# Branch prefetch hints moved from the closing section to the middle of the main loop

**Trace summary.** One profiled execution on the slowest core, in us unless ns is written; L12 is line 12 of the kernel. 1 busy time (PEld: TensorE's weight loads), 2 busy tenths in 40 slices (PEclk: granted clock), 3 DMA queues, 4 the chain that ended last, 5 costly groups with the idle time before them and its releaser, 6 DMA issues.

```text
span 208.5 us, 4578 instructions; the slowest of 8 cores (206.5 to 208.5 us)
## 1 busy us (share of the span) xinstructions
PE 194.2 (93%) x1670; PEld 170.5 (82%) x1670; DVE 162.5 (78%) x474; ACT 157.4 (75%) x364; POOL 15.2 (7%) x18
## 2 busy tenths in 40 slices
PE   8198999999999999999999999999999999999940
PEld 8088888888888888888888888888888888888820
DVE  0658999999999999999999999879976660144450
ACT  2859999999999999999999999999592000144430
POOL 1020003003000300300030030003000000000000
PEclk9759999999999999999999999999999999999995
DMA  5999999999999899989998999976000000001110
GB/s 141 306 333 347 305 313 341 321 319 335 346 308 292 300 255 294 299 283 322 313 289 240 314 291 292 251 236 204 0 0 3 2 0 3 0 32 47 53 62 22
DMA packets 7658, 43.86 MB, mean 210 GB/s; under 512 B 848, under 2 KB 1872, under 8 KB 2640
## 3 DMA queue, kind: packets, MB, share of 16 engines
q1 hardware_dynamic: 7632, 43.52, 66.9%
HBM read 42.47 MB, written 1.05 MB: 209 GB/s over the span
## 4 chain that ended last, share of the span: by engine, by line
PE 89%; DMA 4%; ACT 2%; DVE 1%; SPq 1%; issue 0%; DVEq 0%
PE acc L933 27%; PE acc L930 27%; PE acc L931 27%; DMA score_sb<-w_columns_attn 4%; PE acc L965 4%; PE acc L902 2%; PE acc L956 1%; PE acc L894 1%; SPq L348 1%; ACT act_out L429 1%; ACT act_out L423 1%; PE acc L912 1%; DVE mean_T L774 0%; DVE out_rows_sb L784 0%; DVE x_plus L778 0%
## 5 line engine op out<-in xcount | busy, mean ns | idle before, releaser
L933 PE MATMUL acc<-arena 128*128 128x257 f16 x512 | 139.5, 275 | 0.0
L931 PE MATMUL acc<-arena 128*128 128x257 f16 x512 | 139.0, 272 | 0.0
L930 PE MATMUL acc<-arena 128*128 128x257 f16 x512 | 138.7, 272 | 0.0
L681 DVE SCALAR_TENSOR_TENSOR arena<-r_bc,u_word,arena 128x1024 f32<-128x1024 f32 (+1 forms) x65 | 82.1, 1263 | 8.8 <-PE acc L933 8.7
L411 ACT ACTIVATE arena<-arena 128x1024 bf16<-128x1024 int32 x64 | 66.5, 1042 | 0.0
L931 PEld LDWEIGHTS acc<-arena 128*128 128x128 f16 x512 | 49.6, 97 | 8.2
L930 PEld LDWEIGHTS acc<-arena 128*128 128x128 f16 x512 | 50.4, 99 | 6.4
L933 PEld LDWEIGHTS acc<-arena 128*128 128x128 f16 x512 | 49.7, 97 | 6.5
L460 ACT ACTIVATE arena<-arena,value_scale 128x256 f16<-128x256 f32 x64 | 30.2, 494 | 0.1
L669 DVE SCALAR_TENSOR_TENSOR arena<-arena,value_scale 128x256 f16<-128x256 f32 x64 | 29.6, 473 | 0.0
L621 DVE SCALAR_TENSOR_TENSOR dot_out<-arena,wa_bc 128x256 bf16<-128x256 f32 x72 | 27.0, 417 | 3.2 <-ACT wa_bc L465 2.7
(11 more groups left out here) (61 smaller groups left out, 87.6 us busy)
## 6 DMA issues: line engine op xcount, KB each, us to landing
arena<-adj_columns SPq DMA_DIRECT2D x32, 1024.0 KB, 7.8
arena<-x_nodes SPq DMA_DIRECT2D x7, 1024.0 KB, 10.3
x_own<-x_nodes SPq DMA_DIRECT2D x4, 256.0 KB, 5.2
out_rows<-out_rows_sb SPq DMA_DIRECT2D x8, 128.0 KB, 2.0
score_sb<-w_columns_attn SPq DMA_DIRECT2D x1, 258.0 KB, 7.6
w_sb<-w_rows SPq DMA_DIRECT2D x1, 256.0 KB, 12.3
```

The lines of the kernel that those rows point to most:

```text
L681: nc.vector.scalar_tensor_tensor(out=word[:, j % WORD_RING, rows], in0=r_bc[:, rows], scalar=u_word[:, j:j + 1], in1=mask[:, j % MASK_RING ...
L930: nc.tensor.matmul(sums, high, value_high, start=(j == 0), stop=False)
L931: last = nc.tensor.matmul(sums, rest, value_high, start=False, stop=False)
L933: last = nc.tensor.matmul(sums, high, value_rest, start=False, stop=(j == TILES - 1))
```

**Timings so far.**

| what | before |
|---|---|
| time, median of 3 runs | 209.99 us (209.8 to 210.2) |
| the profiled execution's own time | 210.43 us |
| its span on the slowest core | 208.5 us |
| spans of the 8 cores | 206.5 to 208.5 us |
| TensorE busy | 194.2 us (93%) |
| VectorE busy | 162.5 us (78%) |
| ScalarE busy | 157.4 us (75%) |
| end of the last computing instruction, the last rows on VectorE | 202.2 us |

**Task.**

```python
h = jnp.maximum(_layernorm(x, axis=-1), 0.0)
# _L0_gnn_ref(adj, h, W, attn):
h = features @ W
s1 = h @ attn[:256, 0]; s2 = h @ attn[256:, 0]
e = jax.nn.leaky_relu(s1[:, None] + s2[None, :], negative_slope=0.2)
e = jnp.where(adjacency > 0, e, NEG_BIG)
attention = jax.nn.softmax(e, axis=1)
x = x + jax.nn.elu(attention @ h)
```

**Change tried.** The four hint instructions move to an earlier place in their engines' streams: SyncE's and the main loops of ScalarE, VectorE and TensorE get them at about the half of the loop. The branches and all other instructions stay.

```diff
--- before.py
+++ after.py
@@ -352,12 +352,13 @@
             sync.dma_start(w_sb[:, :, :], w_dram).then_inc(w_loaded, 16)
             per_group = GROUP // PAIR
             for m in range(1, PAIRS):
+                if m == PAIRS // 2:
+                    hinted = sync.mark_branch_hint_location()
                 load_adj(m)
 
                 if m % per_group == 1 and 2 <= m // per_group + 1 < GROUPS:
                     load_x(m // per_group + 1)
 
-            hinted = sync.mark_branch_hint_location()
             for t in range(OWN):
                 if t == OWN - 1:
                     flag = load_flag(sync)
@@ -502,6 +503,8 @@
 
             for g in range(GROUPS):
                 n = g + 1
+                if g == GROUPS // 2:
+                    hinted = act.mark_branch_hint_location()
                 for k in range(GROUP):
                     j = g * GROUP + k
                     if g == 0 and k == SCORED_AT:
@@ -542,7 +545,6 @@
                 nc.scalar.activation(exp_part[:, t % 2, :], neg_part[:, t % 2, :], ACT.Exp, scale=-1.0) \
                     .then_inc(exp_part_ready, 1)
 
-            hinted = act.mark_branch_hint_location()
             for t in range(OWN + 1):
                 if t < OWN:
                     mean_of(t)
@@ -727,6 +729,8 @@
             for g in range(GROUPS):
                 n = g + 1
                 more = n < GROUPS
+                if g == GROUPS // 2:
+                    hinted = dve.mark_branch_hint_location()
                 for k in range(GROUP):
                     if more and k == GROUP - 1:
 
@@ -807,7 +811,6 @@
 
             dve.wait_ge(s2_ready, len(PARTS))
             check_scores()
-            hinted = dve.mark_branch_hint_location()
             for t in range(OWN):
                 if t > 0:
                     keep_T(t - 1)
@@ -934,6 +937,8 @@
                 return last
 
             for j in range(TILES - HELD):
+                if j == TILES // 2:
+                    hinted = pe.mark_branch_hint_location()
                 if j == 0:
 
                     pe.wait_ge(first_half_ready, 1)
@@ -978,8 +983,6 @@
             add_held(0, 0, HELD)
             for t in range(1, OWN):
 
-                if t == OWN - 2:
-                    hinted = pe.mark_branch_hint_location()
                 before = HELD_BEFORE_FIRST if t == 1 else HELD_BEFORE
                 add_held(t, 0, before)
                 transpose_means(t - 1)
```

**Effect.** Run time went down by 1.5%.

The changed kernel takes 206.81 us (206.78 to 207.01) against 210.0 us (209.8 to 210.2): the ratio is 0.985, with a 95% interval of 0.9833 to 0.9867. The profiled execution took 207.01 us, and its slowest core has a span of 205.2 us against 208.5 us before.

A forecast was written before the change was run, and what follows sets the result against it. TensorE was taken to bound the main loop without idle time, and VectorE alone the end, by 3.6 us. Less some 0.2 us, 210.0 - 3.4 = 206.6 us; the prediction was 206.7 us, range 206.2 to 210.8 us.

The forecast's parts named there:

- That the end was held by VectorE alone, by 3.6 us, and that the rest of the kernel would not move: Behind the last store: VectorE reaches its closing drain at 208.2 us, TensorE at 204.6; only this 3.6 us can move.
- That VectorE's old hint was lost: At VectorE's last branch: its code is fetched only once the branch is taken, though the hint ran at 171.6 us.
- That it was lost because the sequencer had by then fetched past the branch: VectorE's hint at 171.6 us: if this is why it was lost, an earlier one is kept and saves 3.6 us less 0.2.
- The size: At the kernel's end: 3.6 us less some 0.2 us, so 210.0 - 3.4 = 206.6 us.
- What the prediction read into the instruction queues: Between 175 and 204 us only TensorE-sized blocks come in; four blocks on the other queue come after 204.
- The way to a slower time: Early hints fetched at once, then thrown out; TensorE fetches after the branch or once in the main loop: about 210.8 us.
- VectorE gains and TensorE loses: At the closing branch: both engines then wait side by side, so 210.0 us; chance of within 0.2% in all 0.31.

**Why the prediction was right.**

The main cause of the 3.2 us: VectorE no longer waits, behind its last branch, for the code that the branch leads to. The four engines branch over a long general program to the end of the kernel, where each runs a closing drain, and the kernel ends when all have. The program comes in blocks by DMA. Before, VectorE's closing drain came 3.6 us after TensorE's (208.2 against 204.6 us), since its hint was lost; after, the two are 0.2 us apart (204.94 and 204.76 us).

- **That the end was held by VectorE alone, by 3.6 us, and that the rest of the kernel would not move:** right. The branch is reached at 204.3 us after and 204.2 us before. With the hints of the other three engines moved and VectorE's left in its old place the kernel took 210.12 us, ratio 1.0013; with VectorE's hint alone moved 18 instructions ahead it took 207.13 us, ratio 0.9865.
- **That VectorE's old hint was lost:** right. Without any hint on VectorE the kernel took 209.9 us, ratio 1.0006.
- **That it was lost because the sequencer had by then fetched past the branch:** right in kind, and the runs made it sharper. On VectorE the point of no return is the request for the next block, made about when the engine enters the block of its branch. With VectorE's hint at a place where it ran at 157.4 us, the kernel took 207.13 us; with the same hint nine instructions later, at 165.0 us, it took 209.96 us; the packet that the request brought started at 165.7 us. With 85 small instructions added ahead of the old hint, so that a block began between the hint and its branch, the hint ran later (176.8 us instead of 171.6) and counted: 207.08 us.
- **The size:** 3.4 us were forecast (the 3.6 us that VectorE was late, less 0.2 us) and 3.2 us measured. The sum gave 206.6 us and the forecast was 206.7 us, 0.1 us below the 206.81 us measured.
- **What the prediction read into the instruction queues, that no block for VectorE came from 175 to 204 us and four on its queue came after 204 us:** the counts are right, but they prove less than they seemed to. In the changed kernel too no block comes on that queue from 175 to 204 us, since the hint, by the account above, takes effect at the request behind the packet at 165.9 us; three blocks still come after the branch; and the fourth of the kernel before starts at 208.8 us, when VectorE has already drained. The forecast rested on the time of VectorE's drain, which was enough.
- **The way to a slower time, that early hints would be fetched at once and thrown out by later blocks:** it didn't happen. TensorE's branch took 0.39 us after an early hint at 104.2 us, as it did after a late one, and from the start of the span on its queue carried 14 blocks instead of 15. The block that is gone came at 193.7 us, 1.8 us behind the old late hint, and so looks like one that this hint had asked for. Between 20 and 160 us, where the early hints ran, both kernels have the same 11 and 7 blocks on the two queues, so an early hint seems to start no fetch by itself here, but to change what a later request asks for; what the blocks hold isn't in the traces.
- **The chance left to "VectorE gains and TensorE loses":** this is a real way to lose the gain, as a run with VectorE's early hint and no other showed: TensorE stood in its branch for 4.2 us and the kernel took 210.36 us. In the change itself TensorE's early hint was in use, so it didn't happen.

The Trainium skill, Runtime: NRT & Kernel Launch, section "Instruction fetch mechanics", says that a taken branch whose target isn't among the blocks held has to wait for a DMA of the target. The trace agrees: VectorE's drain came 4.0 us after its branch without a served hint and 0.6 us with one, and TensorE stood in its branch for 4.2 us without one and 0.4 us with one. The same section of the Trainium skill gives blocks of 16 KiB for the engines; in these traces that holds for TensorE's queue alone, and the other queue brings 8 KB at a time (between 20 and 150 us of the kernel before, 10 blocks with 0.16 MB together on TensorE's and 7 with 0.06 MB on the other). The measurement decides: VectorE's last block began 66 instructions ahead of its branch, and the block size sets where such a place can lie.

**What to carry to other kernels.**

On VectorE a hint for a taken branch had to run before the engine asked for the block that follows the block of the branch; distance in instructions or microseconds didn't help as such, and 85 added instructions turned a bad place into a good one, so code added or removed ahead may do the opposite. Put the hint a full block or more ahead of the branch (117 to 131 instructions on VectorE), in a straight stretch: it took some 50 ns there. Read it at the end of the trace, engine by engine, by the time from the branch to the closing drain (on the slowest cores 0.4 to 0.6 us when the code is there and 3.8 to 4.2 us when it isn't), and remember that one late engine hides the others: the gain comes only when every engine with a far target has its code.

**What the runs showed of the hardware that was not expected.**

- A hint that came too late on VectorE did nothing at all (ratio 1.0006 without it), while TensorE's late hint, at 191.9 us in the kernel before, seems to have been served by a block of its own: two packets on TensorE's instruction queue between 175 and 204 us against one with the early hint or none. Why TensorE could still take it wasn't tried.
- The waiting shows in different places: in TensorE's branch itself (393 against 4207 ns) but not in VectorE's, which is recorded with 89 ns whether its hint counted or not, and is followed by nothing for 3.8 to 4.0 us in the runs with a lost hint.
- The transfer of the block is the smaller part of the wait. In the kernel before VectorE branched at 204.2 us, the three blocks that came next on its queue, of which one must be its own, had all landed by 205.8 us, and its drain came at 208.2 us. What fills the remaining 2.4 us isn't known: no run here tried it.
- ScalarE and SyncE need no hint: they drained within 0.5 us of the branch without one. That the end of the kernel lies in a block which straight-line fetching brings anyway is the likely reason, since their general programs are the short ones; it was argued from the program and not tested by itself.
